# Two groups of heads in one PSUM bank, counts by four matmuls, and two smaller moves

## The edit

Output rows of a group of four heads lie at partitions 32i to 32i+8 of the bank O. After the change two groups share the bank: V has 25 columns a head, 8 values and a column of ones either from column 0 (even groups) or from column 16 (odd groups), and zeros elsewhere. Both groups accumulate, and one copy, one set of transposes and one division serve the pair. The column of V is written by four operations instead of one. The zeros are written once at the start. The routing counts, in which tile t takes the sums of all tiles before it, go from ten matmuls of 32 columns to four, each with one tile's columns repeated over all later tiles. Two scatters of sequence 13 go from its slot 68 to 72, behind the third norm's root of sequence 15 (slot 31 of that, 71 of sequence 13). The first two loads of rank 0 take one sequence each in place of one load of two.

```diff
-PE_AT = {... "by_token": 9, ...}
-ACT_AT = {... "save": 7, ...}
-DVE_AT = {... "den": 9, "rden": 10, "ctx": 11, ...}
+PE_AT = {... "by_token": 14, ...}
+ACT_AT = {... "save": 12, ...}
+DVE_AT = {... "den": 14, "rden": 15, "ctx": 16, ...}
...
-             "scatter": {NB - 3: (64,) * 6 + (68,) * 4 + (72,) * 6, NB - 2: (66,) * 3 + (68,) * 13}}
+             "scatter": {NB - 3: (64,) * 6 + (68,) * 2 + (72,) * 8, NB - 2: (66,) * 3 + (68,) * 13}}
...
-        VONE = pair("VONE", [P, TILES, NH, DH + 1])
+        VONE = pair("VONE", [P, TILES, NH, BESIDE + DH + 1])
...
-            for i in range(NB // 2):
-                sp.wait_ge(plane_laid, NB + 2 * i + 2)
-                sp.dma_start(YB[:, 2 * i:2 * i + 2, :, :], y4_planes[0, :, 2 * i:2 * i + 2]).then_inc(last_in[i], 16)
+            for i, (lo, hi) in enumerate(LAST_PARTS):
+                sp.wait_ge(plane_laid, NB + hi)
+                sp.dma_start(YB[:, lo:hi, :, :], y4_planes[0, :, lo:hi]).then_inc(last_in[i], 16)
...
-                        nc.vector.memset(VONE[i][:, :, :, DH:DH + 1], 1.0).then_inc(setup_dve, 1)
+                        nc.vector.memset(VONE[i][:, :, :, :], 0.0).then_inc(v_zeroed, 1)
+                        dve.wait_ge(v_zeroed, i + 1)
+                        heads = VONE[i][:, :, :, :].rearrange("p t (g a i) w -> p (t g) a i w", a=2, i=4)
+                        nc.vector.memset(heads[:, :, 0, :, DH], 1.0)
+                        nc.vector.memset(heads[:, :, 1, :, BESIDE + DH], 1.0).then_inc(setup_dve, 1)
...
-                nc.vector.tensor_tensor(dst, lc[:, :, :, 0:DH],
-                                        RDEN[:, :, :].unsqueeze(3).to_broadcast([P, TILES, 4, DH]),
-                                        ALU.mult).then_inc(ctx_ready, 1)
+                for a in range(2):
+                    at = 4 * DH * (2 * pair + a)
+                    last = nc.vector.tensor_tensor(
+                        CTX[:, :, at:at + 4 * DH].rearrange("p t (h c) -> p t h c", h=4), lc[:, :, a::2, 0:DH],
+                        RDEN[:, :, a::2].unsqueeze(3).to_broadcast([P, TILES, 4, DH]), ALU.mult)
+                last.then_inc(ctx_ready, 1)
...
-                        nc.vector.tensor_tensor(
-                            VONE[c.par][:, :, :, 0:DH], LA[:, :].rearrange("p (t h c) -> p t h c", t=TILES, h=NH),
-                            BV[:, :].rearrange("p (h c) -> p h c", h=NH).unsqueeze(1).to_broadcast(
-                                [P, TILES, NH, DH]), ALU.add).then_inc(v_ready, 1)
+                        for hg in range(4):
+                            own = slice(BESIDE * (hg % 2), BESIDE * (hg % 2) + DH)
+                            mine = slice(4 * DH * hg, 4 * DH * (hg + 1))
+                            added = nc.vector.tensor_tensor(
+                                VONE[c.par][:, :, 4 * hg:4 * hg + 4, own],
+                                tiles(LA)[:, :, mine].rearrange("p t (h c) -> p t h c", h=4),
+                                BV[:, mine].rearrange("p (h c) -> p h c", h=4).unsqueeze(1).to_broadcast(
+                                    [P, TILES, 4, DH]), ALU.add)
+                        added.then_inc(v_ready, 1)
...
-            def save_context(b, hg):
-                act.wait_ge(pv_done, 4 * b.n + hg + 1)
-                after(act, ot_done, 4 * b.n + hg)
+            def save_context(b, pair):
+                act.wait_ge(pv_done, 4 * b.n + 2 * pair + 2)
+                after(act, ot_done, 2 * b.n + pair)
...
-                    after(pe, o_saved, 4 * b.n + hg)
+                    if hg % 2 == 0:
+                        after(pe, o_saved, 2 * b.n + hg // 2)
...
-                    last = nc.tensor.matmul(O[32 * i:32 * i + DH + 1, key * P:SEQ], VONE[b.par][:, key, 4 * hg + i, :],
-                                            att, start=key == 0, stop=key == 2)
+                    last = nc.tensor.matmul(O[32 * i:32 * i + BESIDE + DH + 1, key * P:SEQ], VONE[b.par][:, key, 4 * hg + i, :],
+                                            att, start=key == 0 and hg % 2 == 0, stop=key == 2 and hg % 2 == 1)
...
-                        for t in range(1, TILES + 1):
-                            for before in range(t):
-                                last = nc.tensor.matmul(LA[:, t * NE:(t + 1) * NE], ALLONE[:, :],
-                                                        SEL[:, before, :], start=False,
-                                                        stop=t == TILES and before == t - 1)
+                        for before in reversed(range(TILES)):
+                            later = TILES - before
+                            last = nc.tensor.matmul(
+                                LA[:, (before + 1) * NE:(TILES + 1) * NE], ALLONE[:, :],
+                                SEL[:, before, :].unsqueeze(1).to_broadcast([P, later, NE]),
+                                start=False, stop=before == 0)
```

More of the change, by code:

```diff
@@ L38 @@
 NH, DH = 16, 8
+BESIDE = 16
 FFC = 4
@@ L53 @@
 LN_EPS, SUM_EPS = 1e-5, 1e-9
-PE_AT = {"t1": -17, "sf": -15, "t2": -10, "q": -9, "k": -7, "v": 1, "pv": (5, 6, 7, 7), "by_token": 9, "ct": 28, "wo": 29, "t3": 35, "ff1": (36, 37, 38, 39), "ff2": (41, 42, 43, 44), "t4": 52, "logits": 54, "counts": 66}
-ACT_AT = {"n1T": -17, "n2T": -10, "q_out": -9, "k_out": -7, "q_part2": -8, "k_part2": -6, "save": 7, "ctT": 28, "n3T": 35, "h1": (36, 37, 38, 39), "x2T": 52, "exp": 60}
-DVE_AT = {"stats0": -22, "aggr0": -21, "norm0": -18, "x1": -15, "stats1": -14, "aggr1": -13, "norm1": -11, "q_rest": -9, "k_rest": -7, "v_out": 1, "den": 9, "rden": 10, "ctx": 11, "xm": 29, "stats2": 30, "aggr2": 31, "norm2": 33, "xf": 44, "stats3": 45, "aggr3": 46, "norm3": 49, "lg": 54, "group_max": 55, "group_top": 56, "group_four": 57, "group_mark": 58, "group_left": 59, "masked": 60, "top": 61, "top_four": 62, "top_mark": 63, "sel": 64, "weight_sum": 65, "row": 66, "pos": 66, "carry": 67, "slots8": 67, "idx": 68}
+PE_AT = {"t1": -17, "sf": -15, "t2": -10, "q": -9, "k": -7, "v": 1, "pv": (5, 6, 7, 7), "by_token": 14, "ct": 28, "wo": 29, "t3": 35, "ff1": (36, 37, 38, 39), "ff2": (41, 42, 43, 44), "t4": 52, "logits": 54, "counts": 66}
+ACT_AT = {"n1T": -17, "n2T": -10, "q_out": -9, "k_out": -7, "q_part2": -8, "k_part2": -6, "save": 12, "ctT": 28, "n3T": 35, "h1": (36, 37, 38, 39), "x2T": 52, "exp": 60}
+DVE_AT = {"stats0": -22, "aggr0": -21, "norm0": -18, "x1": -15, "stats1": -14, "aggr1": -13, "norm1": -11, "q_rest": -9, "k_rest": -7, "v_out": 1, "den": 14, "rden": 15, "ctx": 16, "xm": 29, "stats2": 30, "aggr2": 31, "norm2": 33, "xf": 44, "stats3": 45, "aggr3": 46, "norm3": 49, "lg": 54, "group_max": 55, "group_top": 56, "group_four": 57, "group_mark": 58, "group_left": 59, "masked": 60, "top": 61, "top_four": 62, "top_mark": 63, "sel": 64, "weight_sum": 65, "row": 66, "pos": 66, "carry": 67, "slots8": 67, "idx": 68}
 POOL_AT = {"rstd0": -21, "xsf": -20, "rstd1": -12, "x1b": -8, "xfb": -8, "q_less2": -7, "k_less2": -5, "rstd2": 31, "xs": 31, "rstd3": 47, "row": 68, "scatter": (69, 70, 73, 74, 75, 75, 77, 77, 78, 78, 80, 81, 82, 83, 84, 85)}
@@ L201, in build @@
         KP = [sb(f"KP{i}", [P, SEQ], BF16) for i in range(3)]
-        VONE = pair("VONE", [P, TILES, NH, DH + 1])
+        VONE = pair("VONE", [P, TILES, NH, BESIDE + DH + 1])
         OSB = sb("OSB", [P, SEQ])
-        DEN, RDEN = sb("DEN", [P, TILES, 4]), sb("RDEN", [P, TILES, 4])
+        DEN, RDEN = sb("DEN", [P, TILES, 8]), sb("RDEN", [P, TILES, 8])
         CTX, CTXT = sb("CTX", [P, TILES, D]), sb("CTXT", [P, SEQ])
@@ L225, in build @@
         setup_pool, setup_dve, setup_act = sem("setup_pool"), sem("setup_dve"), sem("setup_act")
+        v_zeroed = sem("v_zeroed")
         stacks_zeroed, sfw_ready, qk_weights = sem("stacks_zeroed"), sem("sfw_ready"), sem("qk_weights")
@@ L285, in build @@
         DEEP, YDEEP = 4, 6
+        LAST_PARTS = [(0, 1), (1, 2), *((b, b + 2) for b in range(2, NB, 2))]
         def ring(name, shape, dt=FP32, n=DEEP):
@@ L310, in build @@
         ya_in, yb_in = [sem(f"ya_in{i}") for i in range(4)], [sem(f"yb_in{i}") for i in range(4)]
-        last_in = [sem(f"last_in{i}") for i in range(NB // 2)]
+        last_in = [sem(f"last_in{i}") for i in range(len(LAST_PARTS))]
         out_stored = [sem(f"out_stored{i}") for i in range(YDEEP)]
@@ L638, in mask_group, with context @@
                 last.then_inc(relu_dve, 1)
-            def context(b, hg, step):
-                lc = LC[:, :].rearrange("p (t h r) -> p t h r", t=TILES, h=4)
+            def context(b, pair, step):
+                lc = LC[:, :].rearrange("p (t h r) -> p t h r", t=TILES, r=BESIDE)
                 if step == 0:
-                    dve.wait_ge(ot_done, 4 * b.n + hg + 1)
+                    dve.wait_ge(ot_done, 2 * b.n + pair + 1)
                     return nc.vector.tensor_scalar(DEN[:, :, :], lc[:, :, :, DH], SUM_EPS, None, ALU.add)
@@ L647, in context @@
                     return nc.vector.reciprocal(RDEN[:, :, :], DEN[:, :, :])
```

(55 more changed lines are left out.)

## The computation

```python
# attention, for each sequence
scores = einsum('bhqd,bhkd->bhqk', q, k) / sqrt(8)
att = relu(scores) * causal
att = att / (sum(att, axis=-1, keepdims=True) + 1e-09)
ctx = einsum('bhqk,bhkd->bhqd', att, v)
...
# experts: 4 of 32 for each token, places counted in the order of tokens
oh = one_hot(idx.reshape(-1), 32)
pos = (cumsum(oh, axis=0) * oh).sum(-1) - 1
keep = pos < cap
...
out = einsum('ech,ehd->ecd', silu(xe @ w1) * (xe @ w3), w2) * buf_w
y = zeros.at[buf_tok].add(out)
return layernorm(x + y + z)      # z: the shared expert
```

## Baseline

| what | before |
|---|---|
| time, median of 3 runs | 1223.87 us (1220.71 to 1227.97) |
| the profiled execution's own time / its span | 1229.04 us / 1226.5 us |
| TensorE busy | 1012.0 us (83%) |
| VectorE busy | 754.3 us (62%) |
| ScalarE busy | 502.9 us (41%) |
| GpSimd busy | 786.9 us (64%) |
| from 300 to 400 us: TensorE, VectorE, ScalarE, GpSimd busy | 88.32, 82.11, 53.72, 65.42 us |
| from 680 to 800 us: the same | 73.64, 52.95, 30.75, 85.25 us |
| from 1160 to 1227 us: the same | 54.99, 44.23, 23.40, 41.57 us |

### One profiled run, no edit

How to read it: one execution, slowest core, us unless ns; L and a number is a source line. 1 busy time by engine, 2 the same in 40 slices (tenths; PEclk the granted TensorE clock), 3 DMA queues, 4 the chain that set the end, 5 groups by cost and what they waited for, 6 DMA issues and landing times.

```text
span 1226.5 us, 23488 instructions
## 1 busy us (share of the span) xinstructions
PE 1012.0 (83%) x7800; PEld 583.9 (48%) x7800; DVE 754.3 (62%) x2719; ACT 502.9 (41%) x820; POOL 786.9 (64%) x888
## 2 busy tenths in 40 slices
PE   2568889798889988998899851999988978888696
PEld 1223444344445444443454431677656656665342
DVE  5546777777887788777877732455534434343466
ACT  1345555535555555555455410333322322223007
POOL 3213327647766776677566667777777777777756
PEclk9989999989999999999999965899998988899798
DMA  2677768934543444354344223774644654452595
GB/s 76 156 185 187 200 170 216 208 94 138 145 117 116 144 140 115 117 150 140 91 129 145 76 66 106 231 218 155 202 138 143 184 166 137 136 165 76 201 367 202
DMA packets 220004, 188.43 MB, mean 154 GB/s; under 512 B 19952, under 2 KB 194160, under 8 KB 219888
## 3 DMA queue, kind: packets, MB, share of 16 engines
q1 hardware_dynamic: 120560, 101.11, 28.5%
q10 hardware_dynamic: 76800, 43.59, 13.8%
q0 software_dynamic: 22528, 42.24, 10.5%
HBM read 63.59 MB, written 98.11 MB: 132 GB/s over the span
## 4 chain that ended last, share of the span: by engine, by line
PE 31%; POOL 21%; issue 16%; DVE 15%; ACT 8%; DMA 5%; SPq 2%; ACTq 1%; DVEq 0%; POOLq 0%
POOL y L546 16%; PE O L1193 7%; DVE ATT L633 3%; PE SC L1161 3%; PE LB L1270 3%; DVE NORM_C L616 2%; POOL slots L478 2%; PE SC L1321 2%; DVE STATS L605 2%; DMA y<-OUTB,IDS 2%; DMA KS<-KP 2%; ACT ATT L980 2%; PE LA L1134 2%; ACT ATT L983 2%; SPq L362 2%
## 5 line engine op out<-in xcount | busy, mean ns | idle before, releaser
L546 POOL DMA_INDIRECT y<-OUTB,IDS x320 | 306.5, 958 | 99.2 <-issue 93.6
L478 POOL DMA_INDIRECT slots<-ROWS,IDX x256 | 250.9, 980 | 76.6 <-issue 76.3
L1193 PE MATMUL O<-ATT,VONE 128*9 128x512 f32 (+3 forms) x2048 | 178.6, 444 | 13.6 <-ACT ATT L983 12.5
L633 DVE SCALAR_TENSOR_TENSOR ATT<-SC,CAUSAL 128x512 f32<-128x512 f32 x256 | 163.5, 679 | 31.7 <-PE SC L1161 31.7
L980 ACT ACTIVATE ATT<-SC 128x1024 f32<-128x1024 f32 x128 | 131.3, 1026 | 91.1 <-PE SC L1161 88.3
L1161 PE MATMUL SC<-QS,KS 64*128 64x128 bf16 (+1 forms) x2048 | 128.7, 236 | 39.1 <-DMA KS<-KP 19.6
L1086 ACT ACTIVATE SH<-SC 128x256 f32<-128x256 f32 (+1 forms) x128 | 62.8, 490 | 206.9 <-PE LA L1322 123.4
L458 POOL TENSOR_TENSOR VE<-MV,EPS 128x4 f32<-128x4 f32 x64 | 13.1, 204 | 209.3 <-DVE MV L610 209.0
L1161 PEld LDWEIGHTS SC<-QS,KS 64*128 64x128 bf16 x2048 | 59.0, 95 | 163.9 <-issue 77.9
L1330 PEld LDWEIGHTS LC<-W,HT 128*128 128x128 f32 x384 | 58.0, 211 | 69.6 <-DVE HT L911 45.6
L911 DVE TENSOR_TENSOR HT<-SH,LB 128x512 f32<-128x512 f32 x64 | 35.3, 552 | 88.6 <-PE LC L1330 63.0
(11 more groups left out here) (220 smaller groups left out, 1883.5 us busy)
## 6 DMA issues: line engine op xcount, KB each, us to landing
LIST<-slots SPq DMA_DIRECT2D x32, 810.0 KB
slots<-FILL ACTq DMA_DIRECT2D x64, 324.0 KB, 4.9
y<-FILL ACTq DMA_DIRECT2D x32, 512.0 KB
QS<-QP SPq DMA_DIRECT2D x96, 128.0 KB
KS<-KP SPq DMA_DIRECT2D x96, 128.0 KB
YA<-y SPq DMA_DIRECT2D x8, 1024.0 KB, 10.8
W<-in_w_dram SPq DMA_DIRECT2D x96, 64.0 KB
slots<-FILL ACTq DMA_DIRECT2D x32, 162.0 KB
```

Source lines behind the costliest of these rows:

```text
L478: pool.indirect_dma_start(out=slots[:, :], out_offset=bass.IndirectOffsetOnAxis(ap=IDX[f.par][:, tile, k:k + 1], axis=0), in_=ROWS[f.par][ ...
L546: pool.indirect_dma_start(out=y4[:, :], out_offset=bass.IndirectOffsetOnAxis(ap=IDS[q][:, tile:tile + 1], axis=0), in_=OUTB[q][:, tile, :] ...
L633: last = nc.vector.scalar_tensor_tensor(out=att_diagonal(hg, side, h), in0=SC[:, 2 * (s % 2) + side, :].rearrange("p (k q) -> p k q", k=TI ...
L1193: last = nc.tensor.matmul(O[32 * i:32 * i + DH + 1, key * P:SEQ], VONE[b.par][:, key, 4 * hg + i, :], att, start=key == 0, stop=key == 2)
```

## A guess before measuring

A chain of waits between engines, none of them full, was taken as the bound. 13 x 0.9 = 12 us, scatters about 2, first load at most 1, clearing 2 lost: about 12 us less, 1211 us, 8 in 10 between 1199 and 1223.

## Timing with the edit

New time over old: 0.9946, so faster.

| what | before | after |
|---|---|---|
| time, median of all runs, 12 each | 1225.49 us (1220.71 to 1227.97) | 1219.64 us (1212.87 to 1255.9) |
| ratio | 1 | 0.9946, 95% interval 0.9932 to 0.996 |
| the profiled execution's own time / its span | 1229.04 us / 1226.5 us | 1220.69 us / 1218.9 us |
| TensorE, VectorE, ScalarE, GpSimd busy | 1012.0, 754.3, 502.9, 786.9 us | 1001.4, 753.5, 489.4, 788.6 us |
| from 300 to 400 us: the same | 88.32, 82.11, 53.72, 65.42 us | 87.24, 82.47, 53.82, 67.09 us |

By the ratio the kernel is faster by 0.54%, or 6.6 us of 1225.49. Three of the twelve runs after, at 1249 to 1256 us, ran at a mean granted clock of 0.90 to 0.91 in place of 0.94 to 0.95; they are left out of the ratio.

A forecast was written before the change was run, and what follows sets the result against it.

The forecast's parts named there:

- The gain of a sequence: In the stage where sequences run: terms sum to 1.1 us a sequence, counted as 0.9 us, for 13 sequences.
- the copy: Copy of the output bank beside the second feed-forward copy: lies on the chain, its removal gives 0.58 us a sequence.
- one set of transposes: On TensorE, said to sit where VectorE waits 1.85 us for the product making V: removal gives about 0.65 us.
- the counts: Routing counts, from ten small matmuls to four: about 0.2 us goes, half of it felt, 0.1 us in the sum.
- a way that would take over: Another hop takes over part of the gain of a sequence, so 1.1 us is counted as 0.9 us.
- The place of the transposes: One set in VectorE's 1.85 us wait for the product making V; the other where TensorE waits for a normalisation.
- What was added: On the chain of a sequence: V's write goes from one operation to four, 0.4 us more.
- The write of V in four pieces: On the chain: 0.69 us in one operation becomes 1.1 us in four of 128x128 at 281 ns each.
- the halved steps of the context: Halving the context's steps frees about 0.2 us of VectorE on the chain of a sequence.
- The moved scatters: End of the sequences: two scatters moved behind the last variance root on GpSimd give back about 2 us.
- The smaller first load: The smaller first load gives at most 1 us.
- The start: Setup clears two tiles of 1,600 elements a lane: about 4 us, of which 2 us counted as felt.

## Looking back

### Why the prediction was right in direction and too large in size

The measured time, 1219.64 us, lies in the range forecast and on the side forecast, but the gain is 6.6 us by the ratio where about 12 us were counted. Right was that only work on a hop of the chain of waits counts, and that one of ScalarE's copies is such work. Wrong was the step from there to the sum: two removals were added that lie on ways side by side. That the time still fell into the range is owed to the range's width.

The main cause of the measured gain is one copy of 128x512 on ScalarE, removed from between the second feed-forward activation and the next attention activation. With ScalarE's two copies a sequence put back into the changed kernel as work without use, the kernel took 1.0004 of the time before (interval 0.9978 to 1.0029), and with eight transposes of TensorE put back as well 0.9988 (0.9971 to 1.0005): no gain was left that can be told from nothing, and a sequence took 41.3 us instead of 40.77 us. Both copies were put back together; that this one of the two counts is read from the chain of waits, on which it stood for 0.58 us before the change. The smaller part of the gain is 2 to 3 us at the end of the sequences, where two scatters were moved.

- **The gain of a sequence, forecast as 0.9 us, is 0.43 us** (41.2 to 40.77 us, where the granted clock stays at 1.00), and over the ten distances from the sixth sequence to the last, disturbed ones included, 4.77 us. This is the step that failed; over the 13 sequences counted it is the whole of what is missing (13 x 0.47 = 6.1 us). The forecast added 0.58 us for the copy, 0.65 us for one set of transposes on TensorE and 0.1 us for the counts, less 0.2 us, and took off another 0.2 us for a way that would take over. The copy and the transposes do not follow one another: they lie on two ways, through ScalarE and through TensorE, that run side by side between the same two products. With the copies put back a sequence took 41.30 us, with transposes and copies put back 41.31 us, with the transposes alone 40.98 us. So the copy is worth 0.33 us while the transposes stand, the transposes a further 0.21 us once the copy is gone, and nothing before: 0.54 us, not 1.23 us. The taking over was foreseen, but it cost 0.7 us and not 0.2 us.
- **The place of the transposes was misread.** The forecast put them into the stretch of 1.85 us in which VectorE waits ahead of the write of V. That stretch is 1.89 us after the change. In the trace before, the transposes stand some 3.5 us earlier than that stretch, beside ScalarE's work:

```profile
410.72 0.65 PE L1134 MATMUL LC<-IDENT,OSB 128*128 128x128 f32 x4
```

- **What was added** cost in sum what was forecast. The write of V in four pieces takes 0.88 us, not 1.1 us, as the pieces overlap, where one piece took 0.69 us: 0.2 us more, not 0.4. All that the change adds to a sequence, less what the halved steps of the context and the counts give back, is 0.1 us, as forecast (0.4 less 0.2 and 0.1): 41.2 us before, 41.31 us with copies and transposes put back. The parts of this 0.1 us were not measured one by one, and the copies put back read SBUF and not PSUM.
- **The counts** gave nothing: with them changed but the bank not shared, a sequence was still 41.2 us. Their small matmuls kept TensorE busy for 0.41 us a sequence before and 0.33 us after, 0.08 us less and not 0.2 us. On the chain they went from 0.26 to 0.17 us once, behind sequence 13.
- **The moved scatters**, forecast at 2 us, gave 2 to 3 us in the stretch from the write of V of the last sequence to the load of the first expert's list: 98.63 us in the one trace before, 95.7 to 96.5 us in seven kernels with them moved. Without the sharing they and the other small parts made the kernel 0.999 of before (0.9972 to 1.0008), which agrees and does not prove it by itself.
- **The smaller first load**, forecast at no more than 1 us, gave nothing: from the last store of experts to the end it is 44.51 us before and 44.49 us after.
- **The start**, where the clearing of V was put at about 4 us and 2 us were counted as felt: the two clearings took 1.39 us each. V of the second sequence comes 4.9 us late, that of the sixth 0.9 us early, but the latter mark lies anywhere between 246.8 and 252.9 us in the eight kernels measured, with or without the sharing; whether part of the late start lasts is open.

### What to carry to other kernels

A chain of waits shows one way through a stretch, and work that leaves it is worth no more than the distance to the next way. So removals on two ways between the same two events are not to be added: take off each way what it loses, and the longer of what is left is the new time. The test is cheap: put each removed piece back alone and then both, and compare the repeat distance of the loop, which here told 0.2 us apart where the whole time had an interval of 2 to 3 us to either side. The place of a removed instruction should be looked up on the timeline before it is put down to a wait further on.

### What was not expected of the hardware

From 300 to 400 us before the change, TensorE was busy for 88.32, VectorE for 82.11 and ScalarE for 53.72 of 100 us. Yet the pace was changed most by 0.6 us of ScalarE; taking transposes from TensorE alone gave 0.01 us a sequence. The Trainium skill ("Perfetto Trace Analysis", "Identifying the Most-Contended Engine") advises to find the engine with the highest occupancy and to work on that first, and calls the busy time of matmuls a poor measure for TensorE. By that order ScalarE would not come first here; that VectorE, first by it, would have given less was not tried.

Four writes of 128x128 with 280 ns each took 0.88 us from the first to the end of the last, not 1.12 us, so short operations of VectorE in a row overlapped by about 0.08 us each. And a start at which V of the first sequence came 1.25 us later went with another clock: from 60 to 65 us TensorE's granted clock was 1.00 before the change and 0.50 after it, behind 5 us in which the engine was busy for 2.64 and for 1.85 us.
